# Linear attention read with the values stationary, head variance by a block of ones, and its scale by Ln and Exp on ScalarE

**Profile.** How to read it: one execution, slowest core, us unless ns; L and a number is a source line. 1 busy time by engine, 2 the same in 40 slices (tenths; PEclk the granted TensorE clock), 3 DMA queues, 4 the chain that set the end, 5 groups by cost and what they waited for, 6 DMA issues and landing times. The chain is left out here.

```text
span 1894.1 us, 29243 instructions
## 1 busy us (share of the span) xinstructions
PE 1621.0 (86%) x10784; PEld 1349.0 (71%) x10784; DVE 1141.9 (60%) x2429; ACT 637.9 (34%) x1024; POOL 623.7 (33%) x458
## 2 busy tenths in 40 slices
PE   3668998998998998988998977199989999999995
PEld 2356686686686776776875856188888888888884
DVE  3555366466466375465574553278777777777773
ACT  3223213212222231231132110055545555555552
POOL 2010013013013023022121130455666655665664
PEclk8769989989999999899899879599999999999998
DMA  9932352443444344244334346389999999999995
GB/s 362 347 126 90 117 198 90 146 167 112 136 155 140 107 155 156 91 156 155 129 142 156 122 161 244 114 236 275 252 258 254 259 266 264 268 258 265 262 259 80
DMA packets 89229, 356.48 MB, mean 188 GB/s; under 512 B 14224, under 2 KB 15648, under 8 KB 68000
## 3 DMA queue, kind: packets, MB, share of 16 engines
q1 hardware_dynamic: 56352, 287.88, 44.1%
q0 software_dynamic: 32768, 67.26, 16.2%
HBM read 294.54 MB, written 60.56 MB: 187 GB/s over the span
## 5 line engine op out<-in xcount | busy, mean ns | idle before, releaser
L543 POOL DMA_INDIRECT out<-e_y,table x128 | 237.2, 1853 | 217.1 <-issue 186.9
L336 PE MATMUL bank<-e_xt_hi,e_gu_hi 128*128 128x256 f32 x1024 | 294.9, 288 | 1.6 <-DVE e_xt_lo L1325 1.6
L482 POOL TENSOR_TENSOR rstd<-var_e,const 128x2 f32<-128x2 f32 (+1 forms) x40 | 66.1, 1658 | 698.0 <-DVE var_e L1182 445.7
L337 PE MATMUL bank<-e_xt_lo,e_gu_hi 128*128 128x256 f32 x1024 | 290.3, 283 | 0.0
L338 PE MATMUL bank<-e_xt_hi,e_gu_lo 128*128 128x256 f32 x1024 | 290.3, 283 | 0.0
L336 PE MATMUL bank<-normed_hi,cring 128*128 128x256 f32 x704 | 217.5, 309 | 34.4 <-DVE normed_lo L1216 21.5
L337 PE MATMUL bank<-normed_lo,cring 128*128 128x256 f32 x704 | 209.3, 297 | 0.0
L338 PE MATMUL bank<-normed_hi,cring 128*128 128x256 f32 x704 | 208.8, 297 | 0.0
L336 PEld LDWEIGHTS bank<-e_xt_hi,e_gu_hi 128*128 128x128 f32 x1024 | 196.6, 192 | 1.8 <-issue 1.8
L337 PEld LDWEIGHTS bank<-e_xt_lo,e_gu_hi 128*128 128x128 f32 x1024 | 197.0, 192 | 0.0
L338 PEld LDWEIGHTS bank<-e_xt_hi,e_gu_lo 128*128 128x128 f32 x1024 | 196.9, 192 | 0.0
(11 more groups left out here) (188 smaller groups left out, 3277.1 us busy)
## 6 DMA issues: line engine op xcount, KB each, us to landing
cring<-cw_split SPq DMA_DIRECT2D x88, 1024.0 KB, 5.2
e_w<-in_ew SPq DMA_DIRECT2D x64, 1024.0 KB, 5.8
cring<-cw_split SPq DMA_DIRECT2D x88, 512.0 KB, 5.0
e_w<-in_ew SPq DMA_DIRECT2D x64, 512.0 KB, 5.9
cw_split<-cring SPq DMA_DIRECT2D x11, 1536.0 KB, 6.0
cw_raw<-in_cw SPq DMA_DIRECT2D x11, 768.0 KB, 8.4
out<-resid SPq DMA_DIRECT2D x9, 512.0 KB, 3.0
weights<-in_gw SPq DMA_DIRECT2D x1, 4128.0 KB, 21.1
```

The costliest lines, as they stand in the source:

```text
L336: eng.matmul(out_, w_hi, m_hi, start=start, stop=False)
L337: eng.matmul(out_, w_hi, m_lo, start=False, stop=False)
L482: eng.tensor_tensor(dst, src, c["neg_half"][:, 0:n], ALU.pow).then_inc(done, 1)
L543: eng.indirect_dma_start(out, bass.IndirectOffsetOnAxis(ap=table[:, e * HALVES + h, 0:1].bitcast(u32), axis=0), e_y[e % 2][:, h, :], None, ...
```

**Starting point.**

| | before |
|---|---|
| median of three runs | 1900.05 us |
| profiled execution: time / span | 1895.88 us / 1894.1 us |
| mean granted TensorE clock | 0.928 of full speed |
| TensorE busy over the span | 1621.0 us (86%) |
| VectorE / ScalarE / GpSimd busy | 1141.9 / 637.9 / 623.7 us |
| TensorE busy from 160 to 1000 us | 764.66 of 840.00 us |
| VectorE / ScalarE busy from 160 to 1000 us | 477.76 / 216.93 us |
| GpSimd power for the head variance, 128x16, two a group | 2894 ns each |
| transfer engines' share, 160 to 1000 us | 0.41 |
| step b_read on VectorE (line 1173), 16 times | from 124.3 to 1071.5 us |

**Reference program.**

```python
# 16 heads; q, k have 16 features a head, v has 32
S = S * exp(gt)[..., None] + kt[..., None] * vt[..., None, :]
ot = einsum('bhk,bhkd->bhd', qt, S)
...
mu = mean(o, axis=-1, keepdims=True)      # over the 32 features of a head
var = var_(o, axis=-1, keepdims=True)
o = (o - mu) * rsqrt(var + 1e-05)
o = silu(xn @ Wg + bg) * o
x = x + o @ Wo
```

**Modification.** In b_read the values become the stationary operand (32 columns) and pair_t the moving one (128 columns). The output arrives transposed, with features on partitions, four heads in the four blocks of 32 partitions. So the transposes before the output projection (nT0, nT1) are gone. The mean over a head is not taken any more; instead VectorE subtracts each head's mean from the columns of the value weights, once, in the first group. ScalarE squares the output straight from PSUM; one matmul per tile with a 128x128 matrix that has blocks of ones (`quad`) sums the squares over each head and spreads the sum to all its partitions; ScalarE takes Ln and Exp with scale -0.5 of it. VectorE multiplies the output by the gate and then by that scale. The gate is computed transposed as well (`columns` in place of `rows`), its bias is added by ScalarE, per partition, and not by VectorE from a broadcast tile.

```diff
-            "b_read1", "b_variance0", "b_variance1", "c7", "b_gated0", "b_gated1", "c8", "cy7", "c9", "cy8",
-            "next_norm", "c10", "b_turn_out0", "cy9", "b_turn_out1", "cy10", "c_norm", "b_out", "c_turn",
+            "b_read1", "b_variance0", "b_variance1", "c7", "c8", "cy7", "b_spread0", "c9",
+            "cy8", "b_spread1", "next_norm", "c10", "b_turn_out0", "cy9", "b_turn_out1", "cy10", "c_norm", "b_out", "c_turn",
...
 # ScalarE
-                    for t in range(TILES):
-                        wait_evacuated(eng, f"gg{t}", g)
-                        eng.activation(temp[:, t, :], silu_g[:, t, :], ACT.Tanh, scale=0.5).then_inc(g_tanhed, 1)
+                    for n in range(2):
+                        wait_full(eng, f"gg{n}", g)
+                        for m in range(2):
+                            k = 2 * n + m
+                            last = eng.activation(gate_in[:, k, :], bank(f"gg{n}")[:, m * GT:(m + 1) * GT], ACT.Identity,
+                                                  bias=bg[:, k:k + 1])
...
                 elif name[:-1] == "b_read":
-                    eng.wait_ge(o_centered, g * TILES + t + 1)
-                    eng.activation(temp[:, t, :], o_sb[:, t, :], ACT.Square).then_inc(o_squared, 1)
-                elif name[:-1] == "b_turn_out":
-                    turn_back(f"nT{t}", o_t, t, g)
+                    wait_full(eng, f"o{t}", g)
+                    eng.activation(square[:, t, :], bank(f"o{t}")[:, :], ACT.Square).then_inc(o_squared, 1)
+                elif name == "b_spread0":
+                    for t in range(TILES):
+                        wait_full(eng, f"vb{t}", g)
+                        freed(eng.activation(spread[:, t, :], bank(f"vb{t}")[:, :], ACT.Ln, scale=1.0 / HD, bias=vec[:, VEC_N - 1:VEC_N]),
+                              f"vb{t}")
+                    for t in range(TILES):
+                        wait_evacuated(eng, f"vb{t}", g)
+                        eng.activation(spread[:, t, :], spread[:, t, :], ACT.Exp, scale=-0.5).then_inc(rstd_spread, 1)
...
 # TensorE
                 elif name == "b_silu":
-                    for t in range(TILES):
-                        rows(f"gg{t}", normed_t, t, wg_g, g)
+                    for n in range(2):
+                        columns(f"gg{n}", wg_g, normed_t, 2 * n, g)
...
-                        last = eng.matmul(bank(f"o{t}")[:, h * HD:(h + 1) * HD], pair_t[:, t, 4 * r + 2 * n + par, :],
-                                          v_sb[:, t, h * HD:(h + 1) * HD], start=True, stop=True)
+                        a, hg = h % 4, h // 4
+                        last = eng.matmul(bank(f"o{t}")[32 * a:32 * a + 32, hg * P:(hg + 1) * P], v_sb[:, t, h * HD:(h + 1) * HD],
+                                          pair_t[:, t, 4 * r + 2 * n + par, :], start=True, stop=True)
                     full(last, f"o{t}")
-                elif name[:-1] == "b_turn_out":
+                elif name[:-1] == "b_variance":
                     t = int(name[-1])
-                    eng.wait_ge(o_ready, g * TILES + t + 1)
-                    turn(f"nT{t}", o_sb, t, g)
+                    eng.wait_ge(o_squared, g * TILES + t + 1)
+                    wait_bank_free(eng, f"vb{t}", g)
+                    full(eng.matmul(bank(f"vb{t}")[:, :], c["quad"], square[:, t, :], start=True, stop=True), f"vb{t}")
...
 # VectorE
+                    center = Chain(eng, w_centering, 0)
+                    eng.wait_ge(folded, 5 * KD)
+                    for k in range(KD):
+                        center.link(eng.tensor_reduce(head_mean[:, :], heads(wv_g[:, k, :]), AX.X, ALU.add))
+                        center.link(eng.tensor_scalar(head_mean[:, :], head_mean[:, :], 1.0 / HD, None, ALU.mult))
+                        center.link(eng.tensor_tensor(heads(wv_g[:, k, :]), heads(wv_g[:, k, :]), per_head(head_mean[:, :]),
+                                                      ALU.subtract))
...
                 elif name[:-1] == "b_read":
-                    ch.link(eng.tensor_reduce(head_mean[:, t, :], o, AX.X, ALU.add))
-                    ch.link(eng.tensor_scalar(head_mean[:, t, :], head_mean[:, t, :], 1.0 / HD, None, ALU.mult))
-                    freed(eng.tensor_tensor(heads(o_sb[:, t, :]), o, per_head(head_mean[:, t, :]), ALU.subtract), f"o{t}")
+                    eng.wait_ge(o_squared, g * TILES + t + 1)
+
+                    freed(eng.scalar_tensor_tensor(o_sb[:, t, :].rearrange("p (k t) -> p k t", k=KD),
+                                                   bank(f"o{t}")[:, :].rearrange("p (k t) -> p k t", k=KD), 0.5,
+                                                   silu_g[:, :, t * P:(t + 1) * P], ALU.mult, ALU.mult), f"o{t}")
+                elif name[:-1] == "b_turn_out":
+                    t = int(name[-1])
+                    eng.wait_ge(rstd_spread, g * TILES + t + 1)
                     wait_evacuated(eng, f"o{t}", g)
-
-                    eng.tensor_scalar(spare[:, 0:1], mv[:, 0, 0:1], 1.0, None, ALU.mult).then_inc(o_centered, 1)
-                elif name[:-1] == "b_variance":
...
-                elif name[:-1] == "b_gated":
...
+                    eng.tensor_tensor(o_t[:, :, t * P:(t + 1) * P], o_sb[:, t, :].rearrange("p (k t) -> p k t", k=KD),
+                                      spread[:, t, :].rearrange("p (k t) -> p k t", k=KD), ALU.mult).then_inc(o_ready, 1)
```

More of the change, by code:

```diff
@@ L49 @@
          ("restart", GC * GT), ("even", 1), ("odd", 1), ("expert_id", E), ("expert_slot", E),
-         ("neg_half", 32), ("token", 1)]
+         ("neg_half", 32), ("token", 1), ("quad", P)]
 CONST_N = sum(n for _, n in CONST)
-VEC_N = 2 * KD + GC
+VEC_N = 3 * KD + GC + 1
 XW_N = KD * D + 2 * D + KD * D
@@ L60 @@
            "A00", "A01", "A02", "A03", "A10", "A11", "A12", "A13",
-           "o0", "o1", "nT0", "nT1", "wo0", "wo1"]
+           "o0", "o1", "vb0", "vb1", "wo0", "wo1"]
 AB_BANKS = 4
@@ L91 @@
 C_ALONE += [name for name in TIMELINE if name[:2] == "c_"]
-V_N, V_AB, V_C, A_AB = 4, 36, 67, 3
+V_N, V_AB, V_C, A_AB = 4, 28, 67, 3
 SPLIT_AT = {name: j for j, name in enumerate(["a_scores0", "a_scores1", "a_probs0", "a_probs1", "a_values0", "a_values1",
@@ L122, in link, with build @@
         self.settle()
-def build(nc, x, ctxt, consts, vecs, bg_row, xw, gw, kg2, cw, gate_w, ew, out, phases=2):
+def build(nc, x, ctxt, consts, vecs, xw, gw, kg2, cw, gate_w, ew, out, phases=2):
     f32, i32, u32 = mybir.dt.float32, mybir.dt.int32, mybir.dt.uint32
@@ L153, in build @@
         vec = sb("vec", [P, VEC_N])
-        ln1, ln2, bkg = vec[:, 0:KD], vec[:, KD:2 * KD], vec[:, 2 * KD:VEC_N]
-        bg_b = sb("bg_b", [P, D])
+        ln1, ln2, bg, bkg = vec[:, 0:KD], vec[:, KD:2 * KD], vec[:, 2 * KD:3 * KD], vec[:, 3 * KD:3 * KD + GC]
         ident_r = sb("ident_r", [P, P], f32r)
@@ L175, in build @@
         row_sum = sb("row_sum", [P, TILES, H])
-        head_mean = sb("head_mean", [P, TILES, H])
+        head_mean = sb("head_mean", [P, H])
         n_stats = sb("n_stats", [P, TILES, 6])
@@ L234, in build @@
         gate_z = ab("gate_z", [P, GC * GT])
-        silu_g = ab("silu_g", [P, TILES, D])
+        silu_g = ab("silu_g", [P, KD, GT])
+        gate_in = ab("gate_in", [P, KD, GT])
         q_even = normed[:, 0, :].rearrange("p (c t) -> p c t", c=GC)
@@ L242, in build @@
         k_dec = temp[:, 0, :].rearrange("p (c t) -> p c t", c=GC)
-        gate_e, gate_sum = silu_g[:, 0, :], silu_g[:, 1, :]
+        gate_e, gate_sum = silu_g[:, 0:2, :].rearrange("p a t -> p (a t)"), silu_g[:, 2:4, :].rearrange("p a t -> p (a t)")
+        square = temp
+        spread = gate_in[:, :, :].rearrange("p k t -> p (k t)").rearrange("p (t n) -> p t n", t=TILES)
         o_sb = probs
@@ L279, in build @@
         softplus_done, decay_in, decays = sem("softplus_done"), sem("decay_in"), sem("decays")
-        g_tanhed = sem("g_tanhed")
-        o_centered, o_squared, o_ready = sem("o_centered"), sem("o_squared"), sem("o_ready")
+        g_biased, g_tanhed = sem("g_biased"), sem("g_tanhed")
+        o_squared, rstd_spread, o_ready = sem("o_squared"), sem("rstd_spread"), sem("o_ready")
+        w_centering = sem("w_centering")
         w_loaded = [[sem(f"w_loaded{part}{n}") for n in range(SLOTS)] for part in range(2)]
@@ L386, in _ @@
             eng.dma_start(vec[:, :], vecs).then_inc(small_in, 16)
-            eng.dma_start(bg_b[:, :], bg_row.to_broadcast([P, D])).then_inc(small_in, 16)
             eng.dma_start(wkg2[:, :], kg2).then_inc(small_in, 16)
@@ L487, in ab_power @@
                 flat_r = rstd[:, :, :].rearrange("p t h -> p (t h)")[:, at:at + n]
-                power(var_ready, rstd_ready, g * 5 + k + 1, flat, flat_r, n)
+                power(var_ready, rstd_ready, g * 3 + k + 1, flat, flat_r, n)
             def step(name, g):
@@ L498, in step @@
                     ab_power(g, 1, 0, TILES)
-                elif name[:-1] == "b_variance":
-                    t = int(name[-1])
-                    ab_power(g, 2 + t, t * H, H)
```

(66 more changed lines are left out.)

**Outcome.** Faster: a run takes 3.1% less time than it did.

The changed kernel takes 1842.55 us (median of four runs; 1838.29 to 1847.48) against 1900.51 us before (1895.84 to 1908.57, now four runs): the ratio is 0.9692, 95% interval 0.965 to 0.9733, 58 us less. The forecast was 1864 us, range 1840 to 1887, so the time lies inside, close to the lower end. The profiled execution took 1843.69 us.

What follows compares the result with a forecast made beforehand. TensorE was taken to bound the group stage; about 4.2 us a group, 29 us for seven groups, and 7 us in the first group gave 1900 - 29 - 7 = 1864 us, range 1840 to 1887.

Steps and rivals of the forecast that it cites:

- What bounds the stretch: From 160 to 1000 us TensorE bounds the kernel, busy 764.66 of 840.00 us; work taken off it shortens the period.
- The step that was mis-sized: Linear attention read: 9.4 us a group falls to 2.9, as in the cross attention's 64 matmuls; 6.5 us saved.
- The transposes: Eight transposes of the gated output go: 1.2 us a group saved, about 0.6 us returning as waiting for h_lo.
- The block of ones: Two added matmuls, four instructions of 128x512, cost 1.9 us a group, like the value projection of the context.
- The wait of 1 us for the second Square: b_variance1, right behind b_read1, must wait for a Square, about 1 us a group.
- table loads, Ln and Exp: ScalarE per group: two more loads of 1.28 us, four Identity, two Ln, two Exp, all covered by c9's matmuls.
- The gate projection: Gate matmuls on TensorE, now computed transposed, keep their price.
- The first group: Read falls from 13.83 to about 4 us, chain saves perhaps 4, centring adds about 6.5; net about 7 saved.
- The way to slower: ScalarE's Ln, Exp, table loads and late Squares delay TensorE 8 us a group; near 1915 us; chance over 1% slower 0.04.

**Why the prediction was right, and where its size was off.**

The forecast was 1864 us, range 1840 to 1887, and the kernel took 1842.55 us. Direction and path were right, the size too small: 36 us were forecast and 58 came, and the time lies only 2.6 us inside the range. A period of a group was to become 4.2 us shorter and became 6.3 us shorter (136.5 to 130.2 us). Point by point:

- **What bounds the stretch.** It was said that TensorE sets the period of a group, so that work taken from it shortens the kernel. This held: over the six middle periods TensorE is busy for 748.12 of 819.23 us before and 703.71 of 781.28 us after, and with the read alone turned in the kernel before, the time fell to 1836.05 us.
- **The main cause.** The read of the linear attention with the values stationary carries the gain. Its matmuls keep TensorE busy for 17.6 us in the whole run instead of 83.5. Turned alone in the kernel before it saves 64 us (1900.3 to 1836.05), 7.8 us a period; put back alone in the changed kernel it costs 79.9 us (1922.43 against 1842.55). The Trainium skill, page "TensorEngine Tiling (Array Packing)", section "When to Use Tiling", names this swap: where the moving side has 32 columns, swap it with the stationary side and use 4x column tiling. The trace agrees: 9.4 to 10.6 us a group after the first became 2.0 or 2.1.
- **The step that was mis-sized.** The read was priced at 9.4 us falling to 2.9, or 6.5 us a group, with the clock left out. Two things were wrong in it. The 2.9 us came from the cross attention's matmuls, some of which had run at half clock there; with none at half clock the same shape takes 2.0 to 2.2. And the old read made TensorE's clock fall from 1.00 to 0.50 in its own middle, for about 10 us in each group after the first, which slowed the rest of the read and the first part of the MLP step behind it; none of that second part was in the sum. With the read turned, these stretches are gone. So a period became 7.8 us shorter with the read alone turned, where 6.5 us were forecast for it, and all else in the change gave back 1.4 us (128.8 to 130.2 us), where 2.3 us were forecast. Instruction time and clock were told apart by adding 5.1 us a group of other, wide matmuls behind the new read: the clock stayed at 1.00 there, and the kernel took 1881.76 us, 39.2 us more, whereas the old read costs 79.9 us in the same kernel. So about half of the old read's price in the changed kernel is instruction time and half, about 41 us over the run, is put down to the clock. In the kernel before, where the turned read saves 64 us, the same sum leaves about 25 us for the clock.
- **What the clock took back.** The changed kernel still has shorter stretches at half clock in other places, 13 of them from 150 to 1000 us where the kernel before has 8. In five of the six middle groups one of them falls on the cross attention's output projection, which then takes 8.2 to 8.8 us in place of 7.1 (in the kernel before one group shows this, with 8.0 us), and the output projections are 11.5 us more busy in all (116.7 to 128.2 us). The net rise of the mean granted clock is 0.928 to 0.945.
- **The transposes.** Their removal was to save 1.2 us a group of work, half of it lost to a longer wait. The work did go, 10.6 us in all, but from the end of MLP step c10 to the end of cy10 a group takes 4.8 us before and 5.0 us after: TensorE waits there for h_lo, the low part of the MLP's hidden values that VectorE writes, and this wait rose from 35.0 to 40.2 us over the run. Their removal gave nothing. With the read turned and the transposes kept, the same stretch even takes 3.9 us; why it is about 1 us longer in the changed kernel was not tried.
- **The block of ones.** It was priced at 1.9 us a group and takes 2.0 (16.9 us in all). The wait of 1 us for the second Square did not come. This is the timeline of the changed kernel, start and length (line 923 is the read, the two rows of ScalarE's line 678 the Squares, line 930 the block of ones, line 339 the MLP). TensorE goes from the read through the two products into the MLP with no idle time that counts, as the second Square is done at 365.75 us and its product starts right then, behind the first:

```profile
363.13 1.96 PE L923 MATMUL bank<-pair_t,v_sb 128*32 128x128 f32 x64
...
364.28 0.60 ACT L678 ACTIVATE q_t<-bank 128x512 f32<-128x512 f32 x1 [4.50 <-PE bank L923]
...
365.01 1.98 PE L930 MATMUL bank<-q_t,const 128*128 128x512 f32 x4
365.15 0.60 ACT L678 ACTIVATE q_t<-bank 128x512 f32<-128x512 f32 x1 [0.28 <-PE bank L923]
...
366.44 0.68 PE L339 MATMUL bank<-normed_hi,cring 128*128 128x256 f32 x1
```

- **ScalarE.** It was said that table loads, Ln and Exp stay hidden behind the MLP's matmuls; no row given for it showed this. They do stay hidden after the first group: ScalarE has four loads of 1.28 us a group in place of two, 40.6 us more busy time in the run, and TensorE waits for the scaled output before the output projection 3.4 us in the whole run, all of it in the first group. The Trainium skill, page "ScalarE: Activation LUTs", section "What ACT_TABLE_LOAD costs", puts a load at about 1283 ns; the trace shows 1283 ns.
- **The gate projection.** It was to keep its price, and did: the two groups of matmuls that hold it take 228.3 us before and 226.9 us after.
- **The first group.** Net 7 us were forecast. The centring takes 6.6 us on VectorE but pushed the read's start from 116.33 to 119.55 us, only 3.2 us: from 54 us to the read, VectorE's waits for ScalarE's half of the weight split fell from 19.8 to 16.4 us. From the start of the read to the end of the output projection the group takes 20.2 us in place of 33.5. Net that is 10 us.
- **The way to slower** that was named, ScalarE holding up TensorE with 8 us a group, did not come.

With the old read, the rest of the change makes the kernel 22 us slower than before (1922.43 against 1900.3 us); with the new read it costs 6.5 us. The clock is the likely part of this difference of 15.6 us. As an estimate, take the span times the missing share of the mean clock (this counts half clock also where the engine is idle): with the old read 136 us in the kernel before (1894.1 x 0.072) and 148 us in the changed one (1919.7 x 0.077), with the new read 103 (1836.0 x 0.056) and 101 us (1841.8 x 0.055). So the rest of the change brings about 11 us more loss of clock beside the old read and none beside the new one. Why it does so stays open.

**What to carry to other kernels.**

A matmul that loads 128 columns of weights to move only 32 past them is dear: one starts every 111 ns here at full clock, against every 30 ns on average (1.95 us for 64) when the 32-column side is stationary and four of them fill the array's columns. How much of this comes from the smaller load and how much from the four working side by side was not separated. Such a swap is worth making even if what follows must be rebuilt around the transposed output; try the read alone first, since here all of the gain was in it. Before pricing TensorE work, read the granted clock in narrow windows over it: the duration of a group can hold a half-clock stretch that the change removes or moves.

**What the hardware showed that was not expected.**

The granted clock fell to half while TensorE was shown busy without a gap, in the middle of 64 matmuls with 128 weight columns and 32 moved columns, about 4 us after their start in each of the seven groups after the first; up to the fall one matmul began every 111 ns, and behind it every 213 ns. (The profile models the ends of matmuls, so busy means that instructions follow on each other, not that the array is full.) The Trainium skill, page "TensorE: Matmul & The Clock Gate", section "What's actually happening", describes two states, 1.2 GHz when the engine has been idle and 2.4 GHz when busy. The two levels agree with this trace; the fall does not go with an idle engine here, as the profile shows the engine busy before it and in it. With 5.1 us a group of wide matmuls at the same place the clock stayed at 1.00, and with the old read put back 0.50 came again. Why the one run of matmuls brings the lower clock and the other does not was not tried. The same page, section "LDWEIGHTS (loading the stationary operand)", has the load go with the number of weight columns at 1.2 columns a ns, so 107 ns for 128. The trace comes near it at full clock, with one matmul of the old read every 111 ns, though the profile shows each single load as 192 ns long; at half clock it is one every 213 ns.
